# First feed-forward chunk with tokens as the stationary operand, tile 0 ahead of tile 1, with new norm and VectorE orders

**Profiler page.** The page is one execution under the profiler, slowest core; times in us unless marked ns, Lnnn a source line. Parts: engine busy times, 40 slices in busy tenths (PEclk is TensorE's granted clock), DMA queues, the critical chain, the costliest instruction groups (busy, mean ns, idle before and its releaser), DMA issues.

```text
span 360.8 us, 6024 instructions; the slowest of 8 cores (359.3 to 360.8 us)
## 1 busy us (share of the span) xinstructions
PE 353.1 (98%) x2162; PEld 310.6 (86%) x2162; DVE 313.5 (87%) x627; ACT 197.7 (55%) x348; POOL 85.4 (24%) x58
## 2 busy tenths in 40 slices
PE   8999999999999999999999999899999999999996
PEld 8878788888888888887776889799999999999995
DVE  4999999889998878887798588999999999999963
ACT  2457565766557565574785635555544444445530
POOL 0054355532455313440675302000000000000000
PEclk9999999999999999999999999999999999999999
DMA  6997644346334263212101000001000111000001
GB/s 171 296 282 115 194 119 118 80 99 140 109 104 129 76 198 110 89 36 76 51 22 37 3 2 29 31 29 31 29 31 30 38 42 40 29 31 0 2 0 58
DMA packets 13853, 28.04 MB, mean 78 GB/s; under 512 B 1664, under 2 KB 4480, under 8 KB 13824
## 3 DMA queue, kind: packets, MB, share of 16 engines
q1 hardware_dynamic: 13824, 27.66, 27.5%
HBM read 27.13 MB, written 0.52 MB: 77 GB/s over the span
## 4 chain that ended last, share of the span: by engine, by line
PE 86%; DVE 6%; DMA 3%; issue 2%; SPq 1%; ACT 1%; DVEq 0%
PE bank L443 23%; PE bank L444 22%; PE bank L445 22%; PE bank L528 3%; DMA x_others<-x_in 3%; PE bank L575 2%; PE bank L704 2%; PE bank L556 2%; PE bank L557 2%; PE bank L559 2%; DVE w_f L1159 1%; PE bank L591 1%; PE bank L580 1%; PE bank L570 1%; PE bank L571 1%
## 5 line engine op out<-in xcount | busy, mean ns | idle before, releaser
L444 PE MATMUL bank<-xT,w_hi 128*128 128x256 f32 x252 | 70.9, 281 | 0.0
L445 PE MATMUL bank<-xT,w_lo 128*128 128x256 f32 x252 | 70.8, 281 | 0.0
L443 PE MATMUL bank<-xT,w_hi 128*128 128x256 f32 x252 | 70.8, 281 | 0.0
L770 ACT ACTIVATE w_hi<-w_f 128x1024 fp32r<-128x1024 f32 x48 | 50.5, 1056 | 30.0 <-DVE w_f L1159 29.0
L397 POOL TENSOR_TENSOR wh_lo<-wqk_raw,wh_hi 128x1024 fp32r<-128x1024 f32 x15 | 36.0, 2403 | 109.0 <-ACT wh_hi L770 90.7
L1165 DVE TENSOR_TENSOR w_lo<-w_f,w_hi 128x1024 fp32r<-128x1024 f32 x45 | 54.8, 1219 | 0.5 <-ACT w_hi L770 0.5
L443 PEld LDWEIGHTS bank<-xT,w_hi 128*128 128x128 f32 x252 | 47.6, 189 | 0.5
L444 PEld LDWEIGHTS bank<-xT,w_hi 128*128 128x128 f32 x252 | 47.4, 188 | 0.5
L445 PEld LDWEIGHTS bank<-xT,w_lo 128*128 128x128 f32 x252 | 47.7, 189 | 0.0
L443 PE MATMUL bank<-xT,wh_hi 128*128 128x256 f32 (+1 forms) x132 | 44.1, 334 | 0.4 <-DVE wh_lo L1044 0.2
L445 PE MATMUL bank<-xT,wh_lo 128*128 128x256 f32 (+1 forms) x132 | 44.1, 334 | 0.0
(11 more groups left out here) (152 smaller groups left out, 818.3 us busy)
## 6 DMA issues: line engine op xcount, KB each, us to landing
wqk_raw<-wqk_in SPq DMA_DIRECT2D x16, 512.0 KB, 4.3
wv_raw<-wv_in SPq DMA_DIRECT2D x16, 256.0 KB, 6.8
wo_raw<-wo_in SPq DMA_DIRECT2D x16, 256.0 KB, 3.8
scales_gu<-scales_gu_in SPq DMA_DIRECT2D x16, 256.0 KB, 3.5
packed<-codes_in SPq DMA_DIRECT2D x15, 192.0 KB, 5.6
x<-x_in SPq DMA_DIRECT2D x2, 256.0 KB, 3.3
x_others<-x_in SPq DMA_DIRECT2D x2, 256.0 KB, 9.5
rope_t<-rope_in SPq DMA_DIRECT2D x1, 512.0 KB, 11.1
```

What stands on the lines that cost most here:

```text
L443: pe.matmul(dst, hi, rhi, start=first, stop=False)
L444: pe.matmul(dst, hi, rlo, start=False, stop=False)
L445: return pe.matmul(dst, lo, rhi, start=False, stop=last)
L770: act.activation(dst, src, ACT.Copy).then_inc(done, 1)
```

**Old kernel.**

| | before |
|---|---|
| median of 3 runs | 363.44 us (362.63 to 381.25) |
| the profiled execution's own time | 362.98 us |
| its span (slowest core; cores 359.3 to 360.8) | 360.8 us |
| PE busy | 353.1 us (98%) |
| VectorE (DVE) busy | 313.5 us (87%) |
| ScalarE (ACT) busy | 197.7 us (55%) |
| GpSimd (POOL) busy | 85.4 us (24%) |
| granted clock, mean of a core | 0.998 to 1.000 |
| one scaling of a gate or up unit, VectorE, line 1159 | mean 1256 ns, x32 |
| one low part of a unit, VectorE, line 1165 | mean 1219 ns, x45 |
| chain that ended last | PE 86%, DVE 6%, DMA 3% |

**Computes.**

```python
def _layernorm(x, axis=-1, eps=1e-05):
    m = jnp.mean(x, axis=axis, keepdims=True)
    v = jnp.var(x, axis=axis, keepdims=True)
    return (x - m) / jnp.sqrt(v + eps)

x = x + _L0_attn_ref(_layernorm(x), Wq, Wk, Wv, Wo)            # 16 heads, causal, rope
x = x + _L0_xattn_ref(_layernorm(x), ctx_1024, Wq, bq, Wk, bk) # einsum('bln,bmn->blm', normed x, attention)
x = x + _L0_ffn_ref(_layernorm(x), ...)                        # 4-bit weights, hidden 4096:
    gate = jnp.einsum('th,nh->tn', xt, Wg)
    up = jnp.einsum('th,nh->tn', xt, Wu)
    inter = gelu(gate) * up
    out = jnp.einsum('tn,hn->th', inter, Wd)
```

**Change tried.** Chunk 0's gate and up take a token tile as the stationary operand and 256 features as the moving one, so that tile 0 can start alone; tile 1's transpose stands between tile 0's high and low products. The gated product of chunk 0 then has tokens on the partitions and is turned by four transposes within chunk 1. Each tile has its own norms throughout, and ScalarE applies tile 0's last one. VectorE scales the gate unit of chunk 1 in the last head, takes a cross-attention copy over from ScalarE and the low part of chunk 0's down unit over from GpSimd, and has a new order in the tail and in the chunk loop. ScalarE loads its tables at other places. Semaphore bookkeeping is cut from the diff; `nth_split` is `nth_unit` less chunk 0's down unit.

```diff
--- before.py
+++ after.py
-NORM_WAIT = 9
+TURN_WAIT = 3
...
-        TURNED_BY = ((0, 1), (1, 1), (0, 2), (0, 3))
         TURNED_BANKS = (PT_BANK, V_BANK, K_BANK, Q_BANK)
-        MIX_BANKS = ((SB_BANK, SB_BANK), (K_BANK, Q_BANK))
+        MIX_BANKS = ((SB_BANK, SA_BANK), (K_BANK, Q_BANK))
...
                 if s == H - 2:
                     cross_normalise(1)
                     cross_normalise(2)
+                lo_of_output_weights(s + 2)
                 if s == H - 1:
                     cross_normalise(3)
-                lo_of_output_weights(s + 2)
                 if s // G + 2 < NG:
                     lo_of_value_weights(s // G + 2, s % G)
                 if s in FIRST_WEIGHTS[:2]:
                     lo_of_ffn(0, FIRST_WEIGHTS.index(s))
-            lo_of_ffn(0, 2)
...
-            keep_clock(NORM_WAIT, O_BANK)
+
+            def first_gate_up(t, w, of_lo):
+
+                dst, rows = bank[2 * w][:, t * Q:(t + 1) * Q], slice(t * P, (t + 1) * P)
+                for c in range(KC):
+                    cols = slice(c // 2 * FW, (c // 2 + 1) * FW)
+                    hi, lo = w_hi[0][:, w, c % 2, cols], w_lo[0][:, w, c % 2, cols]
+                    if of_lo:
+                        last = pe.matmul(dst, xT_lo[:, c, rows], hi, start=False, stop=c == KC - 1)
+                    else:
+                        pe.matmul(dst, xT_hi[:, c, rows], hi, start=c == 0, stop=False)
+                        last = pe.matmul(dst, xT_hi[:, c, rows], lo, start=False, stop=False)
+                return last
+
             transpose_x(TT + QT)
-            keep_clock(3, O_BANK)
+            keep_clock(TURN_WAIT, O_BANK)
+            pe.wait_ge(s_xt_hi, TT + QT + 1)
+            pe.wait_ge(s_x2, 3)
+            pe.wait_ge(s_fw_lo, nth_split(0, 1))
+            for w in range(2):
+                first_gate_up(0, w, False)
             transpose_x(TT + QT + 1)
-            keep_clock(3, O_BANK)
+            pe.wait_ge(s_xt_lo, TT + 1)
+            for w in range(2):
+                first_gate_up(0, w, True)
+            pe.wait_ge(s_xt_hi, TT + 2 * QT)
+            for w in range(2):
+                first_gate_up(1, w, False)
+            pe.wait_ge(s_xt_lo, TT + QT)
+            for w, done in enumerate((s_gate, s_up)):
+                first_gate_up(1, w, True).then_inc(done, 1)
+
+            def turn_gated():
+                pe.wait_ge(s_gated, 1)
+                for nib in range(2):
+                    for t in range(QT):
+                        last = pe.transpose(bank[PT_BANK][:, nib * Q + t * P:nib * Q + (t + 1) * P],
+                                            gated[:, 0, t * Q + nib * P:t * Q + (nib + 1) * P], ident[:, :])
+                last.then_inc(s_gturn, 1)
...
                     for nib in range(2):
                         dst = bank[2 * w + f % 2][:, nib * Q:(nib + 1) * Q]
-                        parts = []
                         for c in range(KC):
                             cols = slice(c // 2 * FW + nib * P, c // 2 * FW + (nib + 1) * P)
-                            parts.append((w_hi[f % 2][:, w, c % 2, cols], w_lo[f % 2][:, w, c % 2, cols],
-                                          xT_hi[:, c, 0:Q], xT_lo[:, c, 0:Q]))
-                        if f == w == nib == 0:
-                            for c, (hi, lo, xhi, xlo) in enumerate(parts):
-                                pe.matmul(dst, hi, xhi, start=c == 0, stop=False)
-                                pe.matmul(dst, lo, xhi, start=False, stop=False)
-                            pe.wait_ge(s_xt_lo, TT + QT)
-                            for c, (hi, lo, xhi, xlo) in enumerate(parts):
-                                last = pe.matmul(dst, hi, xlo, start=False, stop=c == KC - 1)
-                        else:
-                            for c, part in enumerate(parts):
-                                last = product(dst, *part, c == 0, c == KC - 1)
+                            last = product(dst, w_hi[f % 2][:, w, c % 2, cols], w_lo[f % 2][:, w, c % 2, cols],
+                                           xT_hi[:, c, 0:Q], xT_lo[:, c, 0:Q], c == 0, c == KC - 1)
+                        if (f, w, nib) == (1, 1, 0):
+                            turn_gated()
...
             def down(f):
                 pe.wait_ge(s_glo, f + 1)
-                pe.wait_ge(s_fw_lo, nth_unit(f, 2))
+                if f == 0:
+                    pe.wait_ge(s_down_lo, 1)
+                else:
...
-            pe.wait_ge(s_xt_hi, TT + 2 * QT - 1)
-            pe.wait_ge(s_last_hi, 1)
-            for f in range(NF):
+            for f in range(1, NF):
                 gate_up(f)
-                if f > 0:
-                    down(f - 1)
+                down(f - 1)
             down(NF - 1)
...
+            def copy_turned_x(n):
+                act.wait_ge(s_xt, n + 1)
+                copy(xT_cross[:, :, n % 2 * P:(n % 2 + 1) * P], turned_x(n), s_xt_hi)
+
+            def deviation(t, count):
+                act.wait_ge(s_var, count)
+                act.activation(ln_std[:, t:t + 1], ln_mv[:, t, 1:2], ACT.Sqrt, bias=scaled_eps[:, :], scale=ROOT_SCALE).then_inc(s_std, 1)
+
+            def less_its_mean(t):
+                act.wait_ge(s_x1_mean, t + 1)
+                act.activation(xn[:, t, :], x[:, t, :], ACT.Identity, bias=ln_tmp[:, t:t + 1]).then_inc(s_x1_less, 1)
+
             hi_of_output_weights(H + 1)
             exponentials(H - 1, 0)
             normalise(H - 1, 0)
             exponentials(H - 1, 1)
+            normalise(H - 1, 1)
             hi_of_last_context(0)
-            normalise(H - 1, 1)
-            copy_turned(1)
+            act.wait_ge(s_const, 4)
+            act.activation(ln_std[:, QT:QT + 1], scaled_eps[:, :], ACT.Sqrt)
             act.wait_ge(s_pt, 2 * H)
             copy(pT[:, 2 * P:6 * P], bank[SA_BANK][:, :], s_ptc)
-
-            def copy_turned_x(n):
-                act.wait_ge(s_xt, n + 1)
-                copy(xT_cross[:, :, n % 2 * P:(n % 2 + 1) * P], turned_x(n), s_xt_hi)
-
             copy_turned_x(TT)
             hi_of_last_context(1)
-            act.wait_ge(s_const, 4)
-            act.activation(ln_std[:, QT:QT + 1], scaled_eps[:, :], ACT.Sqrt)
-
-            def deviations(tiles, count):
-                n = slice(tiles[0], tiles[-1] + 1)
-                act.wait_ge(s_var, count)
-                act.activation(ln_std[:, n], ln_mv[:, n, 1], ACT.Sqrt, bias=scaled_eps[:, :], scale=ROOT_SCALE).then_inc(s_std, 1)
-
-            deviations(range(QT), 1)
+            deviation(0, 1)
+            less_its_mean(0)
             copy_turned_x(TT + 1)
-            act.wait_ge(s_x1_mean, 1)
-            for t in range(QT):
-                act.activation(xn[:, t, :], x[:, t, :], ACT.Identity, bias=ln_tmp[:, t:t + 1]).then_inc(s_x1_less, 1)
-            deviations(range(1), 2)
-            deviations(range(1, 2), 3)
+            deviation(1, 2)
+            deviation(0, 3)
+            less_its_mean(1)
+            act.wait_ge(s_x2_mean, 1)
+            act.activation(xn[:, 0, :], x[:, 0, :], ACT.Identity, bias=ln_tmp[:, 0:1], scale=ln_rstd[:, 0:1]).then_inc(s_x2_xn[0], 1)
             hi_of_x(TT + QT)
+            deviation(1, 4)
+            hi_of_ffn(1, 0)
+            hi_of_x(TT + QT + 1)
             hi_of_ffn(0, 2)
-            hi_of_ffn(1, 0)
+            act.activation(ln_std[:, QT:QT + 1], scaled_eps[:, :], ACT.Gelu_apprx_tanh)
+            hi_of_ffn(1, 1)
 
             for f in range(NF):
                 act.wait_ge(s_gate, f + 1)
                 needs(act, s_glo, f - 1)
                 act.activation(gated[:, f % 2, :], bank[f % 2][:, :], ACT.Gelu_apprx_tanh).then_inc(s_gelu, 1)
-                if f == 0:
-                    hi_of_ffn(1, 1)
                 if f + 2 < NF:
                     hi_of_ffn(f + 2, 0)
                 if f > 0 and f + 2 < NF:
                     hi_of_ffn(f + 2, 1)
-                act.wait_ge(s_gated, f + 1)
-                needs(act, s_down, QT * (f - 1))
-                copy(g_hi[:, f % 2, :], gated[:, f % 2, :], s_ghi)
+                if f == 0:
+                    act.wait_ge(s_gturn, 1)
+                    copy(g_hi[:, 0, :], bank[PT_BANK][:, :], s_ghi)
+                else:
+                    act.wait_ge(s_gated, f + 1)
+                    needs(act, s_down, QT * (f - 1))
+                    copy(g_hi[:, f % 2, :], gated[:, f % 2, :], s_ghi)
                 if f == 0:
                     hi_of_ffn(2, 1)
                 if f + 1 < NF:
...
-            def apply_norm(n, t):
-                src, dst = token_tile(t), xn[:, n % 2, :]
-                dve.tensor_scalar(dst, src, ln_mv[:, t, 0:1], ln_rstd[:, t:t + 1], ALU.subtract, ALU.mult).then_inc(s_xn, 1)
...
+                if s == H - 1:
+                    weights(1, 0)
...
+            def aggregate(t, parts):
+                dve.bn_aggr(ln_mv[:, t, :], ln_stats[:, t, 0:parts, :].rearrange("p a s -> p (a s)")).then_inc(s_var, 1)
+
+            def minus_mean(t, done):
```

(166 more changed lines are left out.)

**Effect.** The edit saved 1.5% of the run time.

The kernel after takes 357.64 us (median of 4 runs, 357.43 to 357.83) against 363.11 us before: ratio 0.9853, 95% interval 0.9841 to 0.9865, so 5.3 us faster. The profiled execution took 357.83 us, its span is 355.8 us against 360.8.

What follows compares the result with a forecast made beforehand. The prediction took TensorE to set the time, idling on filler before chunk 0 while VectorE normalises. Its terms, 2.6 + 1.2 - 0.5 - 0.7 = 2.6 us gained, gave 360.9 us, between 359.2 and 363.2 us.

Steps and rivals of the forecast that it cites:

- What bounds the kernel: Between cross-attention product and chunk 0, TensorE sets the time but runs only filler and transposes, 4.9 us, during VectorE's second norms.
- The overlap: Before chunk 0: tile 0's high and low products run while tile 1 is normalised; gate and up end about 2.6 us sooner.
- The wait before chunk 0's down: At chunk 0's down product: VectorE computes the low gated part earlier, so most of a 1.24 us wait goes; counted 1.2 us.
- the four transposes of the gated product: In chunk 1: four added transposes on TensorE cost 0.5 us.
- What VectorE gives back: Chunk 1: nearly full VectorE takes on moved work and gives back 0.7 us, by waits on the low gated part.
- The strongest way to the other side: Work moved onto VectorE delays tile 1's norm and chunks 1 and 2's first units, 3.5 us beyond freed idle: 364.5 us.

**Why the prediction was right in the tail and missed the chunk loop.**

The 5.3 us have two main causes. First, TensorE does tile 0's feed-forward products while VectorE normalises tile 1; with that overlap taken out alone the kernel took 360.92 us, 2.9 us more than after. Second, VectorE's new order in the chunk loop; with the old order put back alone it took 362.05 us, 3.7 us more. (These differences, and those below, go by each kernel's ratio to the kernel before as measured beside it, so they differ by some tenths from those of the bare times.) The two prices add up to more than the gain, as each is taken with the rest of the change in place: 1.36 us of the second is a wait ahead of chunk 1's down, where the kernel before, with the same order and a later TensorE, had a step of only 8.58 us from chunk 0's down to chunk 1's. Without the overlap the rest of the change is still 2.4 us faster than before.

**What bounds the kernel: right between the cross-attention product and chunk 0.** The prediction said that TensorE runs only filler and transposes for 4.9 us between the cross-attention product and chunk 0, while VectorE works through the norms. Chunk 0 now starts 1.4 us after tile 0's transposes begin, where it was 2.9 us, and these begin 1.8 us sooner (214.06 against 215.85 us), now that tile 0's norm comes first. With the overlap taken out that head start was worth nothing: chunk 0 then started at 217.71 to 218.00 us on the undisturbed cores, against a median of 217.87 in the kernel before.

**The overlap, 2.6 us: measured 2.9 by the times, 2.65 in the trace.** The second figure is how much later chunk 0's down came with the overlap taken out, on a core at granted clock 1.000. Chunk 1 begins at 221.83 instead of about 224.7 us. The forecast placed tile 0's first product near 216 us; it came at 215.49. Tile 1's transpose was forecast near 217.7 and came at 217.51.

**The wait before chunk 0's down, 1.2 us, less 0.5 us for the four transposes of the gated product: right.** The wait of 1.24 us is gone, and the down starts 3.7 us sooner, against a forecast of 3.3.

**What VectorE gives back, 0.7 us: measured 0.56.** The step from chunk 0's down to chunk 1's grew from 8.58 to 9.14 us, with a wait of 0.43 us for the low gated part, at the place that the prediction named. That VectorE has no slack just ahead of it, between the second norm and chunk 1, was shown too: with the scaling of chunk 1's gate unit put back behind the norm the kernel took 359.76 us, 1.7 us more than after.

**The step that failed: "The sum is 2.6 + 1.2 - 0.5 - 0.7 = 2.6 us".** It added up the overlap, the wait before chunk 0's down, the transposes and what VectorE gives back, and has no term for the chunk loop behind chunk 1. The prediction called VectorE "nearly full in the chunk loop", and used that only as a limit on the gain. Up to chunk 1's down the gain was 3.2 us, 0.6 more than the sum; another 1.8 us came in the chunks behind it. The loop was not only nearly full: in most chunks that have a decoding step VectorE needed 8.70 us where TensorE needs 8.44, and TensorE waited for the low gated part in each of them, in holes too short to appear as waits in the profile, which puts TensorE at 8.70 of 8.70 us busy. The diff took the cause away: it moved the scaling of the next down unit from directly behind the subtraction that reads the same buffer. With only this adjacency broken, by one swap in the kernel before, the kernel took 360.92 us, 2.4 us less than before, and its chunks lasted 8.44 us; 2.0 of the 2.4 us lie in the chunk loop, the rest in the spread of the cores ahead of it.

The trace of before held both numbers: the last two steps from down to down, which have no decoding step in them, took 8.44 us and those in the middle 8.70. The same pair of instructions stood 1.35 us apart there too (the subtraction at 338.16, the scaling at 339.51 us) and cost TensorE nothing, as VectorE had room. The prediction read the diff's new place of the scaling only for what it does to the low gated part.

The Trainium skill ("VectorE: DVE Perf Modes", section "The DRAIN you can't avoid") says that a semaphore after each of a row of VectorE copies costs nothing extra. A wait on the instruction just ahead did cost something here: a pair whose second waits for its first starts 1.35 us apart, the other pairs 1.13 to 1.14. The Trainium skill ("Perfetto Trace Analysis", section "Per-engine timelines") says that the next instruction may begin to fetch once the one ahead has finished executing, ahead of the acknowledged write at which its semaphore is set; the trace agrees, as the waiting scaling starts 0.13 us after the subtraction's recorded end (269.21 + 1.22 = 270.43, start 270.56) and the decoding step of the kernel after 0.07 us ahead of that end (266.84 + 1.21 = 268.05, start 267.98).

**The strongest way to the other side** was that the work moved onto VectorE delays tile 1's norm and the first units, for 364.5 us. That did not happen: tile 1's transposes come 0.4 us later than before (217.51 against 217.14 us), and TensorE had tile 0's products to do until then.

**What to carry to other kernels.**

Compare the length of one pass of the loop, start to start, with what the engine that seems busy needs in a pass where the other engines are idle more: here a difference of 3% (8.70 against 8.44 us) was a bound on VectorE, though the profile showed no wait. On an engine that is full, keep something between an instruction and the one that waits for it on the same engine, and between two halves of a hand-over to another engine: here a place of the first kind was worth 0.2 us a chunk, one of the second 0.7 us. An experiment that moves an instruction away from a place also uncovers what it covered there, so read the trace of the experiment before its time.

**What the runs showed of the hardware.**

- A VectorE instruction that waits for the VectorE instruction just ahead starts 1.35 us after it; without the wait 1.13 to 1.14 us (128x1024, f32). The 1.35 us stand in all three kernels whose chunk loop has such a pair: the one before, and the two that were given it back.
- VectorE's hand-over to ScalarE and back cost little more than ScalarE's own work: with nothing in between, VectorE was idle 0.70 us around a copy of 0.63 us (128x512, f32).
- A filler product of 128x128 in f32 is two recorded matmuls and took 0.22 us: 24 of them 5.4 us, from 214.93 to 220.29.
- Tokens or weights as the stationary operand made no difference to TensorE's pace: both shapes start 0.12 us apart with 256 columns.
